# Full attention on eight cores: a lead of 11 row pairs, maxima turned inside a pair, their DMAs issued by two engines

**Profile.** One profiled execution on the slowest core, in us unless ns is written; L12 is line 12 of the kernel. 1 busy time (PEld: TensorE's weight loads), 2 busy tenths in 40 slices (PEclk: granted clock), 3 DMA queues, 4 the chain that ended last, 5 costly groups with the idle time before them and its releaser, 6 DMA issues. The chain is left out here.

```text
span 618.9 us, 11242 instructions; the slowest of 8 cores (612.4 to 618.9 us)
## 1 busy us (share of the span) xinstructions
PE 548.3 (89%) x3926; PEld 351.5 (57%) x3926; DVE 452.0 (73%) x1120; ACT 375.6 (61%) x845; POOL 257.5 (42%) x361
## 2 busy tenths in 40 slices
PE   3877799999999999779999877898989999878997
PEld 1542233333333334557777665686867777656877
DVE  4669889999999732979888974454578889765442
ACT  1430278888888886327777766633466777846532
POOL 3018103320003000026887443567556788634745
PEclk9895589999999999979999999899999999888999
DMA  6393743450030006100003003000032000020011
GB/s 157 105 308 64 119 61 137 72 95 28 2 80 9 1 3 174 69 8 2 6 7 116 31 4 87 1 4 1 2 97 57 6 6 6 5 74 5 6 35 34
DMA packets 31756, 32.21 MB, mean 52 GB/s; under 512 B 11962, under 2 KB 26323, under 8 KB 31700
## 3 DMA queue, kind: packets, MB, share of 16 engines
q1 hardware_dynamic: 31122, 30.71, 19.7%
q10 hardware_dynamic: 578, 0.79, 0.5%
HBM read 22.97 MB, written 7.34 MB: 49 GB/s over the span
## 5 line engine op out<-in xcount | busy, mean ns | idle before, releaser
L1095 ACT ACTIVATE fa_P<-bank 128x512 f32<-128x512 f32 x256 | 139.3, 597 | 65.1 <-PE bank L949 59.7
L1122 DVE TENSOR_REDUCE fa_mx<-bank 128x2 f32<-128x1024 f32 x128 | 154.3, 1224 | 8.2 <-PE bank L919 6.8
L2153 POOL TENSOR_TENSOR la_pn<-la_pr,la_ri 128x512 f32<-128x512 f32 (+1 forms) x64 | 80.5, 1271 | 54.9 <-DVE la_ri L2294 54.8
L966 PE MATMUL bank<-fa_P,fa_V 128*32 128x256 f32 x1024 | 85.9, 396 | 2.8 <-ACT fa_OT L1081 2.2
L1605 PE MATMUL bank<-lw_wqkv,ft_xT 128*128 128x512 f32 x270 | 76.0, 419 | 4.9 <-DVE ft_xT L2312 2.7
L1704 PE MATMUL bank<-la_hT,lw_w 128*128 128x512 f32 x264 | 70.3, 417 | 3.4 <-DVE la_uF L2378 1.9
L1922 ACT ACTIVATE la_pr<-la_sm,la_mn 128x256 f32<-128x256 f32 (+1 forms) x128 | 62.1, 488 | 17.7 <-DVE la_mn L2285 10.9
L2285 DVE CUSTOM_DVE_ANT_0 la_sm<-bank,lw_mask,ft_rn 128x256 f32<-128x256 f32 (+1 forms) x128 | 53.9, 464 | 23.7 <-issue 23.6
L1704 PEld LDWEIGHTS bank<-la_hT,lw_w 128*128 128x128 f32 x264 | 51.0, 200 | 16.4 <-DVE la_uF L2378 2.3
L1605 PEld LDWEIGHTS bank<-lw_wqkv,ft_xT 128*128 128x128 f32 x270 | 49.3, 195 | 18.0 <-ACT ft_xT L1885 4.3
L1932 ACT COPY la_pT<-bank 128x512 f32<-128x512 f32 (+1 forms) x64 | 35.6, 556 | 27.5 <-PE bank L1651 16.6
(11 more groups left out here) (230 smaller groups left out, 1003.2 us busy)
## 6 DMA issues: line engine op xcount, KB each, us to landing
parts_d<-pj_parts SPq DMA_DIRECT2D x8, 512.0 KB, 4.8
lw_stage<-in_L_ffn_wqkv SPq DMA_DIRECT2D x2, 1536.0 KB, 8.0
lw_stage<-in_L_ffn_w SPq DMA_DIRECT2D x4, 640.0 KB
lw_trig<-in_trig SPq DMA_DIRECT2D x2, 1024.0 KB, 6.1
fa_K<-parts_d SPq DMA_DIRECT2D x12, 128.0 KB, 4.5
fa_Q<-parts_d SPq DMA_DIRECT2D x12, 128.0 KB, 6.4
lw_stage<-in_L_ffn_w SPq DMA_DIRECT2D x2, 682.0 KB
pj_x<-in_L_attn_x SPq DMA_DIRECT2D x2, 512.0 KB, 6.1
```

The costliest lines, as they stand in the source:

```text
L966: last = nc.tensor.matmul(pO[h * 32:(h + 1) * 32, cols], V[:, s, kb, h, :], Pr[:, t % 2, h, cols], start=(kb == 0 and part == 0), stop=(kb ...
L1095: nc.scalar.activation(Pr[:, t % 2, h, :], pS[:, i % T, :], ACT.Exp).then_inc(exped.sem, 1)
L1122: nc.vector.tensor_reduce(mx[:, half, :, a, q, kh], row_slot(("row", j)), AX.X, ALU.max).then_inc(row_free, 1)
L2153: nc.gpsimd.tensor_tensor(pn[:, hp % 2, :, lo:], pr[:, hp % 2, :, lo:], inv, ALU.mult).then_inc(s["weighted"].sem, 1)
```

**Old kernel.**

| | before |
|---|---|
| median of 3 runs | 620.09 us (619.85 to 620.8) |
| profiled execution, time | 620.69 us |
| profiled execution, span of the slowest core | 618.9 us (cores: 612.4 to 618.9) |
| TensorE, VectorE, ScalarE, GpSimd busy | 89%, 73%, 61%, 42% of the span |
| exponentials (L1095), mean of one | 597 ns, 256 of them |
| row maxima (L1122), mean of one | 1224 ns, 128 of them |

**Computes.**

```python
h = layernorm(x) * (1 + ca) + sa                  # x: (8, 1024, 256), one batch element per core
q = (h @ wq.T).reshape(b, s, 16, 16).transpose(0, 2, 1, 3)
k = (h @ wk_a.T @ wk_b.T).reshape(b, s, 16, 16).transpose(0, 2, 1, 3)
v = (h @ wv_a.T @ wv_b.T).reshape(b, s, 16, 16).transpose(0, 2, 1, 3)
q, k = rope(q), rope(k)
scores = einsum('bhqd,bhkd->bhqk', q, k) / sqrt(16)
attn = softmax(scores, axis=-1)
x = x + ga * (einsum('bhqk,bhkd->bhqd', attn, v) @ wo.T)
...                                               # then: x + gb * local_transformer(modulated layernorm(x))
```

**Change tried.**

`LEAD` goes from 12 to 11, and with it the step from which the modulation products are made (`MOD_FROM`) and the step of their guard move one step back. In the first row pair behind a unit, the turn of the maxima now stands between the two row jobs, on TensorE, on VectorE and in the order of the slots, and no longer behind both. Of the eight DMAs of a unit SyncE issues four (rows of the first half of the partitions) and ScalarE the other four: for unit 0 before its first exponential, for the others after the second exponential of the step two before the unit begins.

```diff
--- before.py
+++ after.py
@@ -704,7 +704,7 @@
     UNITS = 2 * GROUPS
     STEPS = UNITS * KB
     ROWS = QB * PAIRS * 2
-    LEAD = KB + 4
+    LEAD = KB + 3
     NB = 3
     T = 3
     ROW_T = 2
@@ -726,9 +726,11 @@
 
         def pair(r):
             if r < STEPS:
-                order.extend([("row", 2 * r), ("row", 2 * r + 1)])
+                order.append(("row", 2 * r))
             if turned_at(r) is not None:
                 order.append(("max", turned_at(r)))
+            if r < STEPS:
+                order.append(("row", 2 * r + 1))
 
         for r in range(LEAD):
             pair(r)
@@ -810,6 +812,18 @@
 
             return u // 2, u // 2 % NB, u % 2
 
+        def max_rows(eng, u, e):
+
+
+            n, s, half = place(u)
+            eng.wait_ge(row_free, slot_of["max", u] + 1)
+            for part in range(2):
+                for a in range(PAIRS):
+                    at, col = e * TOP + SROWS + part, (e * PAIRS + a) * QB
+                    dst = Qs[s][at:at + 1, a, half * HALF:(half + 1) * HALF].bitcast(F32)
+                    src = nrow[col:col + QB, half, part, :].bitcast(F32)
+                    eng.dma_start(dst, src).then_inc(max_in[half].sems[s], 16)
+
         with nc.Block() as block:
             @block.sync
             def _(sp):
@@ -828,22 +842,11 @@
                     if n > 1:
                         load_v(n)
 
-                def max_rows(u):
-                    n, s, half = place(u)
-                    sp.wait_ge(row_free, slot_of["max", u] + 1)
-                    for part in range(2):
-                        for e in range(2):
-                            for a in range(PAIRS):
-                                at, col = e * TOP + SROWS + part, (e * PAIRS + a) * QB
-                                dst = Qs[s][at:at + 1, a, half * HALF:(half + 1) * HALF].bitcast(F32)
-                                src = nrow[col:col + QB, half, part, :].bitcast(F32)
-                                sp.dma_start(dst, src).then_inc(max_in[half].sems[s], 16)
-
                 fg.settle(sp)
                 sp.wait_ge(ones, V_ONES + PADS)
                 load(1)
                 for u in range(UNITS):
-                    max_rows(u)
+                    max_rows(sp, u, 0)
                     if u % 2 == 0 and u // 2 + 2 < GROUPS:
                         if u == 0:
                             load_v(1)
@@ -927,10 +930,10 @@
                     nc.tensor.transpose(slot[0:MCOLS, 0, 0:P], nm[:, u % 2, :], ident[:]).then_inc(row_full, 1)
 
                 def row_half(r, part):
+                    if part == 1 and turned_at(r) is not None:
+                        turn_max(turned_at(r))
                     if r < STEPS:
                         row_scores(2 * r + part)
-                    if part == 1 and turned_at(r) is not None:
-                        turn_max(turned_at(r))
 
                 def row_pair(r):
                     for part in range(2):
@@ -1086,8 +1089,13 @@
                         act.wait_ge(projected, n * CT)
                     nc.scalar.copy(aT[:, k, :], pR[:, TURN_SLOT, KT - 1 - k, :]).then_inc(out_high, 1)
 
+                max_rows(act, 0, 1)
                 for t in range(STEPS):
                     for h in range(GH):
+                        if h == GH // 2 and t % KB == KB - 2 and t // KB + 1 < UNITS:
+                            if t // KB + 1 == 2:
+                                act.wait_ge(ones, V_ONES + PADS * (NB - 1))
+                            max_rows(act, t // KB + 1, 1)
                         i = t * GH + h
                         act.wait_ge(scored.sem, i + 1)
                         if h == 0 and t >= 2:
@@ -1140,11 +1148,12 @@
                 def row_pair(r):
                     if r < STEPS:
                         row_max(2 * r)
+                    if turned_at(r) is not None:
+                        max_out(turned_at(r))
+                    if r < STEPS:
                         row_max(2 * r + 1)
                     if r % KB == KB - 1 and r < STEPS:
                         negative(r // KB)
-                    if turned_at(r) is not None:
-                        max_out(turned_at(r))
 
                 def divide(u):
                     n, _, half = place(u)
```

**Outcome.** The kernel now needs 2.5% more time.

The changed kernel takes 636.39 us (median of 4 runs, 635.49 to 639.84) where the kernel before takes 619.97 us: the ratio is 1.0251, with a 95% interval of 1.0201 to 1.03. That is 16.4 us slower by the medians, 15.6 us by the ratio. In some executions the cores of one half of the chip had a lower clock and took longer; a ratio leaves these out, a median doesn't. The profiled execution was the slowest of the four, 639.84 us, with a span of 637.8 us on its slowest core, core 7.

What follows compares the result with a forecast made beforehand. It took the stage as bound by VectorE, TensorE and ScalarE in step. Lead -2.3, ScalarE's stall +7.5, turn -1 and end +1 gave about +5 us, 625 us; it predicted 624.5 us, from 617 to 630.

Steps and rivals of the forecast that it cites:

- ScalarE loses time by issuing: Between exponentials in seven units: four DMA issues of 0.60 us, partly covered, lose about 1.1 us each unit, 7 to 8 us.
- the DMAs were taken to land in time once they were split over two queues: Before the first scores: eight issues, 5.09 us on SyncE, split and turned earlier, land before the shorter lead ends.
- the lead's gain of 2.3 us: Ahead of the first scores: one row pair fewer, 2.3 us gained; the dropped pair returns nearly free in a later step.
- the wait at the stage's end: At the projection: modulation products one step later make scaled output weights late, some 1.5 us waiting; entered as +1.
- The earlier turn: Turn of the maxima inside the row pair: saves little because VectorE is so full, 0 to 2 us; entered as -1.
- the prediction's rivals: One was given: ScalarE's issues hide wholly behind queued exponentials, leaving 617.5 us; chance of faster 0.25.

**Why the prediction had the direction right and the size wrong.**

**The main cause.** The change is slower because ScalarE became the second issuer of the small DMAs of the maxima, in two ways. Its sequencer issues four of them in 2.4 us between exponentials and stalls a pipeline with little slack (VectorE was busy for 20.64 of the 21.4 us of a unit before); and its DMAs are sent while SyncE, now done with its own four, has already started large loads, so that they land late. With the turn inside the row pair alone (a lead of 12, SyncE issuing all eight) the kernel took 0.9978 of the time before (0.9946 to 1.0009). With half the issues moved to ScalarE and the loads held back it took 1.0136 (1.0112 to 1.0161), and with the loads free 1.027 (1.0214 to 1.0326). At the changed kernel's lead of 11 the loads cost less: 636.4 us with them free, 630.9 with them held. With all eight issued by SyncE at a lead of 11 it took 1.0084 (1.0047 to 1.0121), against 1.0251 for the changed kernel: so ScalarE's issues are worth 10.4 us of the 15.6, and the other 5.2 us stay with the shorter lead.

**Right: ScalarE loses time by issuing, and nobody makes it good.** The prediction put four issues of 0.60 us against 1.27 us of exponentials already sent, 1.1 us a unit and 7 to 8 us in all. In the changed kernel four issues took 2.4 us, ScalarE was idle 1.44 us by issue (0.15 us of idle time is usual between pairs), and a quiet unit went from 21.3 to 22.7 us. With a lead of 12, the loads held and the turn inside the pair this cost 8.4 us. With two issues instead of four a unit took 21.4 to 21.5 us, so the cover by exponentials already sent is real. The Trainium skill, page "DMA: Bandwidth & Descriptors", section "Issuing engines are not separate DMA queues", says that issuing from several engines saves only the issuing sequencer's time, which is usually small beside the DMA. This case's trace shows what that time can cost: 0.58 to 0.66 us for a DMA of 2 KB, on an engine that had computing to do.

**Wrong: the DMAs were taken to land in time once they were split over two queues.** The prediction let them land before the shorter lead ends and put no wait for them into any later unit. This is the main step that failed, and the term missing from the sum. The kernel before issued all eight DMAs from SyncE and only then its loads, and no unit behind the first waited for them; the split gave that order up. In the changed kernel SyncE started a load of 1.5 MB at 91.36 us while ScalarE issued until 92.4, and the next unit's scores waited 3.61 us. With the loads held until the maxima had landed, those waits were gone and the kernel took 630.9 us instead of 636.4: some 5.3 us (by the ratios) that the prediction didn't have. Part of it is the clock: on the slowest core the granted clock of TensorE was 0.58 over the 4 us behind that wait. The Trainium skill, page "DMA: Bandwidth & Descriptors", section "Queues, rings and completion order", says that each DMA engine serves its queues in turn, and that a semaphore increment lands only after all earlier writes of that DMA engine, whatever the queue. The late landings agree with it, up to some 10 us after the last issue where the loads went wholly ahead; whether the ring or the order of the increments holds them, no run here tells.

**Wrong: the lead's gain of 2.3 us.** The prediction took the first scores to start one row pair earlier when one pair fewer is made ahead of them. It came to nothing: from the first row scores to the first scores it took 26.9 to 29.7 us over the cores after, 27.9 to 28.7 before, and 28.1 us in the mean both times. Counted from the first row scores the maxima were issued 1.1 us earlier (20.7 instead of 21.9 us behind them, on the profiled cores), and in half the time, but their DMAs went out while the DMA engines were still full with the stacks of the next head group. In the trace before, the DMA share was 1.04 in the 2.7 us until the maxima were issued at 65.0 us, and 0.23 in the 6.2 us behind it; in the changed kernel it was 0.90 in the 6.2 us behind the issue, in part by SyncE's next loads from 65.1 us on. With those loads held the wait stayed (0.7 to 3.6 us). There the scores began 5.4 to 8.3 us after the first issue, depending on the core, but on all eight cores 2.7 to 3.2 us after the DMA engines had emptied (after the last quarter of a microsecond with a DMA share above 0.5). With SyncE issuing all eight the wait stayed too (1.5 to 4.5 us), so it is neither ScalarE nor those loads; what the start of the scores follows in the trace is the end of the stack loads. These were not moved in a run.

The shorter lead also had a cost elsewhere, for which the prediction had only the wait at the stage's end. With SyncE issuing all eight, the ratio was 1.0084 at a lead of 11 and 0.9978 at 12, a difference of 6.6 us: at 11 the scores of units 1 to 6 waited 0.4 to 1.0 us each for the last DMA, and the last unit took up to 26.1 us instead of 23.3.

**The earlier turn was given 0 to 2 us of gain, and gave none that can be told** (0.9978, 0.9946 to 1.0009, which holds that gain as well as none). VectorE's work in a unit is nearly the same with it, 20.77 us against 20.64 before.

**Right: the wait at the stage's end.** The scaling of the output weights was expected to come some 1.5 us too late for the projection. In the changed kernel (core 7) it ended at 257.25 us, and the projection began at 257.35, having waited 0.96 us:

```profile
256.56 0.69 DVE L1249 TENSOR_TENSOR woT<-woT,wmod_rows 128x512 f32<-128x512 f32 x1 [5.86 <-DMA wmod_rows<-mod_d]
...
257.35 1.10 PE L1006 MATMUL bank<-woT,fa_V 128*128 128x256 f32 x4 [0.96 <-issue]
```

Such a wait stands on seven of the eight cores (0.3 to 1.0 us), and on no core of a run with a lead of 12.

**The sum.** Predicted: -2.3 for the lead, + 7.5 for the stall, - 1 for the turn, + 1 for the end, about 5 us; the last term is less than the 1.5 us that the prediction's own working gives. Measured in steps, each by its ratio to the kernel before and 620 us: 8.4 us for the turn and the stall (lead of 12, issue shared, loads held), 1.8 more at the lead of 11, and 5.3 more with the loads free, which is the 15.6 us in all but rounding. The middle step is within the intervals of its two runs; the last is clear of them. So the stall was nearly right, the lead with the wait at its end was put at a gain of 1.3 us and gave none, and the late DMAs stand neither in the sum nor among the prediction's rivals.

**What to carry to other kernels.**

A DMA issue is work for the engine that issues it: on an engine that computes, count the issues against the instructions already sent (here two of 0.6 us were free behind two exponentials, and four cost 1.3 us each time). When small urgent DMAs are split over two issuing engines, ask what the faster one issues next; one queue that sends the urgent ones first had kept the loads behind them, and beyond the lead nothing waited for them (0.9978 of the time before, with a lead of 12). And a lead can only be cut where what follows it is ready: look at the DMA share in the stretch where the transfers would now go out.

**What the runs showed of the hardware that was not expected.**

Four DMAs of 2 KB, issued by ScalarE at most 3.5 us behind the start of about 1.3 MB of loads issued by SyncE, let the scores start only some 10 us after their last issue; over the last 6.8 us of that the DMA engines were busy to a mean of only 0.10, and from 187 to 192 us of 0.04 (core 5, with a lead of 12 and the DMAs shared):

```profile
187.20:194.00 6.80, 0.18 (x2) 0.18 (x4) 0.66 (x1) 0.28 (x1) 0.00 (x0) 0.81 0.10 18
```

So a small DMA can be late long after the bulk of the traffic has gone. What is left at that time in the trace are small loads of scale rows (16 to 32 KB, 8 to 10 us from issue to landing), spread over all partitions; whether they hold the maxima's DMAs was not tried.
